# Mixture of experts with sorted tokens: earlier weight requests, a deeper ring for x, stores last in the DMA queue

**Trace summary.** The page is one execution under the profiler, slowest core; times in us unless marked ns, Lnnn a source line. Parts: engine busy times, 40 slices in busy tenths (PEclk is TensorE's granted clock), DMA queues, the critical chain, the costliest instruction groups (busy, mean ns, idle before and its releaser), DMA issues. The chain is left out here.

```text
span 4597.4 us, 66126 instructions
## 1 busy us (share of the span) xinstructions
PE 3898.0 (85%) x25471; PEld 3135.2 (68%) x25535; DVE 2592.5 (56%) x5049; ACT 1878.8 (41%) x3254; POOL 1780.1 (39%) x1583
## 2 busy tenths in 40 slices
PE   5799999977775999699999899998894678998887
PEld 5466666645554888577777777777774567787777
DVE  2577776756665555556566555566553444344454
ACT  0455555545554444333323233333231223455454
POOL 4677667602222555211221111221112334526665
PEclk9899999998887989899999999999897788999999
DMA  4455555531221111100000000000001322523332
GB/s 81 94 116 121 121 121 116 114 78 46 69 69 56 38 42 38 59 10 10 10 10 10 10 19 10 10 10 10 10 14 58 120 97 74 75 90 128 129 123 78
DMA packets 192529, 286.46 MB, mean 62 GB/s; under 512 B 24961, under 2 KB 173512, under 8 KB 183512
## 3 DMA queue, kind: packets, MB, share of 16 engines
q1 hardware_dynamic: 174856, 212.89, 18.5%
q0 software_dynamic: 17360, 69.34, 4.9%
HBM read 190.37 MB, written 93.39 MB: 62 GB/s over the span
## 5 line engine op out<-in xcount | busy, mean ns | idle before, releaser
L594 ACT ACTIVATE att_weights<-att_ps_t 128x512 f32<-128x512 f32 x640 | 369.4, 598 | 220.6 <-PE att_ps_t L852 218.1
L711 DVE TENSOR_REDUCE att_neg_max<-att_ps_s 128x1 f32<-128x512 f32 (+2 forms) x768 | 359.2, 505 | 140.2 <-PE att_ps_s L835 140.1
L83 PE MATMUL moe_ps_out<-moe_w_hi,moe_hid_hi 128*128 128x256 f32 x1056 | 314.4, 298 | 92.6 <-DVE moe_hid_lo L2739 92.6
L2624 ACT ACTIVATE moe_hid<-moe_ps_hid,moe_b_col 128x512 f32<-128x512 f32 x264 | 181.8, 689 | 447.8 <-PE moe_ps_hid L85 440.7
L2739 DVE TENSOR_TENSOR moe_hid_lo<-moe_hid,moe_hid_hi 128x512 fp32r<-128x512 f32 x264 | 207.5, 791 | 211.7 <-ACT moe_hid_hi L2627 211.0
L85 PE MATMUL moe_ps_out<-moe_w_hi,moe_hid_lo 128*128 128x256 f32 x1056 | 308.5, 292 | 0.0
L84 PE MATMUL moe_ps_out<-moe_w_lo,moe_hid_hi 128*128 128x256 f32 x1056 | 308.2, 292 | 0.0
L83 PEld LDWEIGHTS moe_ps_out<-moe_w_hi,moe_hid_hi 128*128 128x128 f32 x1056 | 210.8, 200 | 123.5 <-DVE moe_hid_lo L2739 112.9
L83 PE MATMUL moe_ps_hid<-moe_xT_hi,moe_w_hi 128*128 128x512 f32 x528 | 225.2, 427 | 74.2 <-DVE moe_xT_lo L2722 74.2
L833 PE MATMUL att_ps_s<-att_k_rows,att_q_rows 96*128 96x512 bf16 (+3 forms) x1024 | 271.1, 304 | 18.4 <-DMA att_k_rows<-att_heads 15.3
L850 PE MATMUL att_ps_t<-att_q_rows,att_k_rows 98*128 98x512 bf16 (+3 forms) x1024 | 271.0, 304 | 1.1 <-ACT att_weights L594 1.1
(11 more groups left out here) (381 smaller groups left out, 11918.2 us busy)
## 6 DMA issues: line engine op xcount, KB each, us to landing
att_heads<-att_head_split SPq DMA_DIRECT2D x64, 384.0 KB, 2.5
att_k_rows<-att_heads SPq DMA_DIRECT2D x192, 128.0 KB, 7.1
att_q_rows<-att_heads SPq DMA_DIRECT2D x32, 384.0 KB, 4.6
h<-att_h SPq DMA_DIRECT2D x16, 512.0 KB, 5.7
att_q_rows<-att_heads SPq DMA_DIRECT2D x32, 256.0 KB, 5.4
attended<-att_xb SPq DMA_DIRECT2D x16, 512.0 KB, 3.2
mlp_x<-attended SPq DMA_DIRECT2D x16, 512.0 KB, 6.0
mlp_res<-h SPq DMA_DIRECT2D x16, 512.0 KB, 5.3
```

Of the source, the lines that this page charges most:

```text
L83: pe.matmul(out, w_hi, x_hi, start=first, stop=False, skip_group_check=shared_bank)
L594: act.activation(weights[:, n % PT_SLOTS, :], ps_t[:, n % BANKS_T, :], ACT.Exp).then_inc(exp_done, 1)
L711: done = dve.tensor_reduce(neg_max[:, u % 3, TT * j + qt:TT * j + qt + 1], bank[:, at:at + (qt + 1) * P], AX_X, ALU.max, negate=True)
L2624: act.activation(hid[:, h % RING, :], ps_hid[:, h % RING, :], ACT.Relu, bias=b1_col[:, n % 3, k:k + 1])
```

**Starting point.**

| | us |
|---|---|
| time, median of 3 (lowest, highest) | 4609.86 (4601.97, 4613.41) |
| profiled execution's own time | 4599.19 |
| its span in the trace | 4597.4 |
| mean granted TensorE clock | 0.916 |

**Task.**

```python
def _L1_ffn_ref(x, gate_w, w1, b1, w2, b2, sw1, sb1, sw2, sb2):
    xf = x.reshape(-1, D)
    gate_scores = xf @ gate_w.T
    gate_probs = jax.nn.softmax(gate_scores, axis=-1)
    top1 = jnp.argmax(gate_probs, axis=-1)
    one_hot = jax.nn.one_hot(top1, N_ROUTING, dtype=xf.dtype)
    masked = xf[None, :, :] * one_hot.T[:, :, None]
    h = jax.nn.relu(jnp.einsum('end,edh->enh', masked, w1) + b1[:, None, :])
    expert_out = jnp.einsum('enh,ehd->end', h, w2) + b2[:, None, :]
    routing_output = expert_out.sum(axis=0)
    shared = jax.nn.relu(xf @ sw1 + sb1) @ sw2 + sb2
    return (routing_output + shared).reshape(B, S, D)
...
h = h + _L1_ffn_ref(_layernorm(h, axis=-1), ...)
```

**Modification.**

- The SyncE list: x is loaded into a ring of six sequences (two before) and normalized rows into a ring of four (two before); in the list of a tile, x loads of the tile after next and an expert's table come ahead of the row loads and of the stores of normalized rows.
- Tiles 0 and 1 are turned straight from the normalized rows in SBUF, and no longer from a copy that went through DRAM.
- At the start the identity has its own semaphore; the other constants and the list's pads are no longer waited for ahead of the first statistics and matmuls. The second expert's table is used in tile 3 (tile 2 before).
- In the sorted tiles GpSimd asks for the weights of tile t+2 right behind the part gather, and for its rows after the bias; the scatter waits for each half of the output.

```diff
--- before.py
+++ after.py
@@ -2318,11 +2318,12 @@
     CHUNK = HIDDEN
     CHUNKS = (W1 + W2) // CHUNK
     TURN_AT = (3, 5)
-    CONSTS = 11
+    CONSTS = 9
     PER_TILE = 2
     COUNT_TILE = (SEQS - PER_TILE) // PER_TILE
     LIST_TILE = COUNT_TILE + 5
-    FOR_TABLE = (1, 2)
+    FOR_TABLE = (1, 3)
+    X_RING, XN_RING = 6, 4
 
     with ExitStack() as ctx:
         def sb(name, shape, dt=F32):
@@ -2346,7 +2347,7 @@
         ident, before, ones = sb("ident", [P, P]), sb("before", [P, P]), sb("ones", [P, P])
         counts, rank = sb("counts", [P, 3, SORTED]), sb("rank", [P, NCOL])
         minus_half = sb("minus_half", [P, TT])
-        x1, xn1 = sb("x1", [P, 2, TT, D]), sb("xn1", [P, 2, TT, D])
+        x1, xn1 = sb("x1", [P, X_RING, TT, D]), sb("xn1", [P, XN_RING, TT, D])
         stats, moments = sb("stats", [P, 2, TT, 6]), sb("moments", [P, 2, TT, 2])
         var_eps, rstd = sb("var_eps", [P, 2, TT]), sb("rstd", [P, 2, TT])
         score_work, score = sb("score_work", [P, D]), sb("score", [P, 2, NCOL])
@@ -2371,12 +2372,12 @@
         ps_out = psum("ps_out", [P, 2, TT, D])
         ps_turn = psum("ps_turn", [P, SEQ])
 
-        consts_in, half_set, b2_part, b2_ready = sem("consts_in"), sem("half_set"), sem("b2_part"), sem("b2_ready")
+        consts_in, ident_in, half_set, b2_part, b2_ready = sem("consts_in"), sem("ident_in"), sem("half_set"), sem("b2_part"), sem("b2_ready")
         raw_in, tables_in, raw_hi, raw_lo = sem("raw_in"), sem("tables_in"), sem("raw_hi"), sem("raw_lo")
         b1_copied = sem("b1_copied")
         relu_done, wide_done, other_summed, other_read = sem("relu_done"), sem("wide_done"), sem("other_summed"), sem("other_read")
-        x1_in = [sem(f"x1_in{b}") for b in range(2)]
-        xn_stored = [sem(f"xn_stored{b}") for b in range(2)]
+        x1_in = [sem(f"x1_in{b}") for b in range(X_RING)]
+        xn_stored = [sem(f"xn_stored{b}") for b in range(XN_RING)]
         stats_done, moments_done, eps_added, rstd_done = sem("stats_done"), sem("moments_done"), sem("eps_added"), sem("rstd_done")
         xn_done, score_done = sem("xn_done"), sem("score_done")
         masks_done, counted, placing, placed = sem("masks_done"), sem("counted"), sem("placing"), sem("placed")
@@ -2404,11 +2405,11 @@
 
             return 0 if t < SEQS else t - SEQS + 1
 
-        def wait_in(eng, t, ring, plain, gathered):
+        def wait_in(eng, t, ring, plain, gathered, first=0):
 
             b = t % ring
             if t < SEQS:
-                eng.wait_ge(plain[b], 16 * (t // ring + 1))
+                eng.wait_ge(plain[b], 16 * len([i for i in range(first, t + 1) if i % ring == b]))
             else:
                 eng.wait_ge(gathered[b], 16 * TT * len([i for i in range(SEQS, t + 1) if i % ring == b]))
 
@@ -2417,17 +2418,17 @@
         @block.sync
         def _(sp):
             def load_x1(s):
-                if s >= 2:
-                    sp.wait_ge(xn_done, TT * (s - 1))
-                sp.dma_start(x1[:, s % 2], tiles_of(x_in, s)).then_inc(x1_in[s % 2], 16)
+                if s >= X_RING:
+                    sp.wait_ge(xn_done, TT * (s - X_RING + 1))
+                sp.dma_start(x1[:, s % X_RING], tiles_of(x_in, s)).then_inc(x1_in[s % X_RING], 16)
 
             def store_xn(s):
                 sp.wait_ge(xn_done, TT * (s + 1))
-                sp.dma_start(tiles_of(xn_dram, s), xn1[:, s % 2]).then_inc(xn_stored[s % 2], 16)
+                sp.dma_start(tiles_of(xn_dram, s), xn1[:, s % XN_RING]).then_inc(xn_stored[s % XN_RING], 16)
 
             def load_xg(t):
-                sp.wait_ge(xn_stored[t % 2], 16 * (t // 2 + 1))
-                if t >= 2:
+                sp.wait_ge(xn_stored[t % XN_RING], 16 * (t // XN_RING + 1))
+                if t >= PER_TILE + 2:
                     sp.wait_ge(turned, FB * (t - 1))
                 sp.dma_start(xg[:, t % 2], tiles_of(xn_dram, t)).then_inc(xg_in[t % 2], 16)
 
@@ -2436,10 +2437,17 @@
                     sp.wait_ge(stored[t % 3], 16 * (t // 3))
                 sp.dma_start(pg[:, t % 3], tiles_of(x_in, t)).then_inc(pg_in[t % 3], 16)
 
+            def load_expert(e):
+                sp.wait_ge(raw_lo, CHUNKS)
+                sp.wait_ge(b1_copied, 1)
+                if e:
+                    sp.wait_ge(other_summed, e)
+                sp.dma_start(raw[:, :], expert_table[e * P:(e + 1) * P, :]).then_inc(tables_in, 16)
+
             load_x1(0)
+            sp.dma_start(raw[:, :], shared_table).then_inc(raw_in, 16)
+            sp.dma_start(ident[:, :], ident_dram).then_inc(ident_in, 16)
             load_x1(1)
-            sp.dma_start(raw[:, :], shared_table).then_inc(raw_in, 16)
-            sp.dma_start(ident[:, :], ident_dram).then_inc(consts_in, 16)
             for e in range(2):
                 sp.dma_start(gates[:, e, :], gate_w[e].partition_broadcast(P)).then_inc(consts_in, 16)
             for e, b in enumerate((sb2, b2[0], b2[1])):
@@ -2448,32 +2456,28 @@
             sp.dma_start(ones[:, :], before_dram[1]).then_inc(consts_in, 16)
             sp.dma_start(counts[:, :, :], counts_dram.rearrange("p (k j) -> p k j", k=3)).then_inc(consts_in, 16)
             sp.dma_start(rank[:, :], rank_dram).then_inc(consts_in, 16)
+            load_pg(0)
+            for s in range(PER_TILE, 2 * PER_TILE):
+                load_x1(s)
             sp.dma_start(list_dram.rearrange("(a b) c -> a (b c)", b=P), pads_dram).then_inc(pads_in, 16)
-            sp.wait_ge(pads_in, 16)
-            sp.sem_inc(consts_in, 16)
             store_xn(0)
             store_xn(1)
-            load_xg(0)
-            load_pg(0)
-            load_xg(1)
 
             for t in range(SEQS):
                 if t + 1 < SEQS:
                     load_pg(t + 1)
-                if t <= COUNT_TILE - 1:
-                    load_x1(PER_TILE * t + 2)
-                    load_x1(PER_TILE * t + 3)
+                for s in range(PER_TILE * (t + 2), PER_TILE * (t + 3)):
+                    if s < SEQS:
+                        load_x1(s)
                 if t + 1 in FOR_TABLE:
-                    sp.wait_ge(raw_lo, CHUNKS)
-                    sp.wait_ge(b1_copied, 1)
-                    if t:
-                        sp.wait_ge(other_summed, 1)
-                    sp.dma_start(raw[:, :], expert_table[t * P:(t + 1) * P, :]).then_inc(tables_in, 16)
-                if t <= COUNT_TILE - 1:
-                    store_xn(PER_TILE * t + 2)
-                    store_xn(PER_TILE * t + 3)
-                if t + 2 < SEQS:
+                    load_expert(FOR_TABLE.index(t + 1))
+                if t + 2 < SEQS and t:
                     load_xg(t + 2)
+                for s in range(PER_TILE * (t + 1), PER_TILE * (t + 2)):
+                    if s < SEQS:
+                        store_xn(s)
+                if t == 0:
+                    load_xg(2)
                 if t == LIST_TILE:
                     sp.wait_ge(listed, 16 * NCOL)
                     sp.dma_start(token_rows[0:SLOTS, :], list_dram.rearrange("(a b) c -> a (b c)", b=P)).then_inc(rows_in, 16)
@@ -2485,24 +2489,20 @@
         def _(pool):
             pool.memset(minus_half[:, :], -0.5).then_inc(half_set, 1)
             pool.wait_ge(half_set, 1)
-            pool.wait_ge(consts_in, 16 * CONSTS)
-            pool.tensor_tensor(b2_sum[:, :], b2_all[:, 0, :], b2_all[:, 1, :], ALU.add).then_inc(b2_part, 1)
-            pool.wait_ge(b2_part, 1)
-            pool.tensor_tensor(b2_sum[:, :], b2_sum[:, :], b2_all[:, 2, :], ALU.add).then_inc(b2_ready, 1)
-            pool.wait_ge(b2_ready, 1)
-
             def norm(s):
-                b = s % 2
+                b, xr, xnr = s % 2, s % X_RING, s % XN_RING
                 pool.wait_ge(moments_done, TT * (s + 1))
                 pool.tensor_scalar(var_eps[:, b], moments[:, b, :, 1], LN_EPS, None, ALU.add).then_inc(eps_added, 1)
                 pool.wait_ge(eps_added, s + 1)
                 pool.tensor_tensor(rstd[:, b], var_eps[:, b], minus_half[:, :], ALU.pow).then_inc(rstd_done, 1)
                 pool.wait_ge(rstd_done, s + 1)
-                if s >= 2:
-                    pool.wait_ge(xn_stored[b], 16 * (s // 2))
-                    pool.wait_ge(score_done, 2 * TT * (s - 1))
+                if s >= XN_RING:
+                    pool.wait_ge(xn_stored[xnr], 16 * (s // XN_RING))
+                    pool.wait_ge(score_done, 2 * TT * (s - XN_RING + 1))
+                    if s < XN_RING + PER_TILE:
+                        pool.wait_ge(turned, FB * (s - XN_RING + 1))
                 for t in range(TT):
-                    pool.tensor_scalar(xn1[:, b, t, :], x1[:, b, t, :], moments[:, b, t, 0:1], rstd[:, b, t:t + 1],
+                    pool.tensor_scalar(xn1[:, xnr, t, :], x1[:, xr, t, :], moments[:, b, t, 0:1], rstd[:, b, t:t + 1],
                                        ALU.subtract, ALU.mult).then_inc(xn_done, 1)
 
             def add_bias(t):
@@ -2543,20 +2543,25 @@
```

(58 more changed lines are left out.)

**Forecast.** The prediction took TensorE's pace, 27 us a tile, as the bound in the mixture phase. Terms of 78 (tiles 1 to 6), 20 (start) and 20 us (sorted tiles) sum to 118 us less: 4492 us, range 4465 to 4530.

**After the run.** Change in run time: -2.6%.

The changed kernel takes 4492.23 us (median of 4, 4485.79 to 4495.58) against 4611.64 us for the kernel before in the same rounds: a ratio of 0.974, 95% interval 0.9715 to 0.9764, or 119 us less. The span of its profiled execution is 4493.5 us, the mean granted clock 0.923.

A forecast was written before the change was run, and what follows sets the result against it.

The forecast's parts named there:

- the start: Mixture start to tile 0: no DRAM trip or constants wait, shared weights set it; about 15 us earlier, 5 in tile 0.
- tiles 1 to 6: Mixture tiles 1 to 6: x a tile ahead gives 28 us a tile, 7 for two sums: 175 us, 78 less.
- the sorted tiles: Last 16 mixture tiles: earlier request removes most of ScalarE's wait for gathered weights; 28.2 to 27 us a tile, 20 less.
- the floor: Sorted tiles: the 27 us a tile they were to fall to, from 28.2 each.
- The forecast's rival: Mixture: 4 MB early loads delay constants and stores, VectorE stands in scores, no tile shorter; 15 us lost, 4625 us; slower 0.02.
- The second table: Tile 2 of the mixture: the second expert's table no longer holds it up; no separate size, within the 78 us.

**Why the total was right and two of its terms were not.**

**The total.** The prediction was 118 us less, 4492 us; measured were 119 us less and 4492.2 us. That it agrees to a microsecond is luck: of its three terms the start was near, tiles 1 to 6 were put 26 us too large and the sorted tiles 20 us too small, and the two errors cancel.

**The cause of the gain.** The mixture phase fell by 116 us in the trace, in three places: its first stretch, up to the end of tile 0, by 23 us; tiles 1 to 6 by 52; the sixteen sorted tiles by 40. The engines did the same work in each. What was removed is time in which TensorE stood behind a late transfer, and the half clock that followed: in tiles 1 to 6 VectorE waited 47.8 us for x, and TensorE 49.4 us for the low parts of the hidden rows that stand behind x in VectorE's list (a low part is what the rounded high part of a value leaves over). The first wait went away and the second fell to 4.2 us. In the sorted tiles ScalarE waited 84.8 us for weights; that went away too, and TensorE's wait for those low parts fell from 31.3 to 9.5 us. Two parts were tested by undoing them alone: with x asked for in its own tile again the kernel took 4533.0 us, about 40 more than changed; with the rows of the sorted tiles asked for ahead of the weights again it took 4529.5 us, also about 40 more. The 23 us of the start were not undone in a run; they are read from the two traces.

**The start (forecast 20 us less, measured 23).** The size was near and the mechanism right in the main. The step was that tiles 0 and 1 no longer wait for normalized rows to go to DRAM and back, nor the norm for pads and constants, so that the shared weights set the start: 15 us earlier, and 5 us less in tile 0. The first full matmul comes 20 us after the phase begins (3558.8 after 3538.4), where it came 42 us after it (3567.7 after 3526.0), so 21 us are in front of it and only 2 behind. The traces show two shares of the way to the first transposition, which is 24 us shorter: the first statistics begin 10 us earlier without the constants, and the transposition comes 0.1 us after the norm and not 11 us. What sets the start now is not quite the weights: they landed at 3547.9, and x of the second sequence, asked for behind them, at 3549.3. VectorE's statistics for it stand ahead of the split of the weights, and that split ahead of the low part that the first matmul needs.

**Tiles 1 to 6 (forecast 78 us less, measured 52).** The mechanism was right and the size too large. VectorE's wait for x went away entirely, and undoing only the early x gave back 38 of the 52 us. The forecast was that with x there a tile ahead VectorE and GpSimd both fit under 27 us a tile, so that a tile takes 28. That step failed: sums of busy time (20 and 17 us a tile) say nothing about order. In the changed kernel a chain of 22 us still runs inside each tile: statistics, two norms of GpSimd, then the second sequence's scores. VectorE stands in those scores, and behind them in its list comes the low part of the turned input that the next tile's first matmul needs. TensorE waited 27.6 us for it in the six tiles before the change and waits 33.7 us after it, 5.6 us a tile, and resumes at half clock. With only those of the scores moved that stood ahead of the low part (four products of 0.43 us a tile), and nothing taken away, tiles 1 to 6 fell from 201 to 166 us and the kernel to 4447.3 us. This is less than the 175 us that the prediction wanted for them: TensorE's pace was judged well, the order of VectorE's list was not.

**Sorted tiles (forecast 20 us less, measured 40).** The mechanism was right and the size too small. The step that was mis-sized was the floor: the forecast took 28.2 us a tile as what there was and 27 as the floor, both averages, the second of a stretch that itself had four tiles of 27 to 29 us. The trace of the kernel before had sorted tiles of 26.0 us and of 31 to 33 in turn. The short ones were the floor: fifteen tiles of 26.0 us and a last one of 20.7, which has no next tile to prepare, make the 411 us that were measured. In a long tile ScalarE stood 7.6 us until the table landed; TensorE idled 2.6 and 3.1 us and ran part of the tile at half clock. Asked for 8 to 9 us earlier, the table is there, no tile is long, and the granted clock is 1.00. The order of the weights alone did it: with them first but the bias behind the row requests, the kernel took 4495.9 us, as much as changed within the measurement.

**Clock.** With the weights late, TensorE idled for 4.1 us in one tile and then had a granted clock of 0.50 for the next four. The Trainium skill, "TensorE: Matmul & The Clock Gate", section "Part 1: The HAM clock gate", describes this as a gate with two levels, 1.2 and 2.4 GHz, of which activity releases the higher; the trace agrees, 0.50 and 1.00 being the plateaus. The prediction has no term for the clock. The same matmuls were busy 13 us less in tiles 1 to 6 (176 to 163) and 17 us less in the sorted tiles (395 to 379), so by this count about a quarter of the first gain and two fifths of the second is clock and not idle time.

**What could have made it slower.** The forecast's rival was that 4 MB of early loads would hold up constants and stores while VectorE still stands in scores, with no tile shorter. Its first half did not happen: the constants stand ahead of the early loads in SyncE's list, x landed 4.5 us after the phase began, and tile 0 ended 23 us earlier. Its second half did: VectorE still stands in scores until the norm is done, and that is what kept tiles 1 to 6 above their forecast.

**The second table.** The forecast gave its move from tile 2 to tile 3 a share. Undone alone it made tile 2 9 us longer and tile 3 5 us shorter, 3.6 us over the phase in the trace, and 4496.7 us in time: not told apart from the changed kernel. The effect of the stores' place in the queue was not tried alone. About 14 us of the 52 in tiles 1 to 6 remain with these and with the deeper ring of normalized rows, undivided.

**What to carry to other kernels.**

When a stage is held by a late transfer, look at single tiles and not at the stage's mean: the shortest tile of the trace is a floor that the kernel has reached, and what the long ones have in front of TensorE is the gain to hope for, idle time and the slower clock behind it. Before taking a floor from busy sums, read the list of each in-order engine for an instruction that waits for a side job and stands ahead of one that the main path needs; moving it behind can be free, as it was here (4492 to 4447 us). Ask first for the transfer that takes longest and is needed first (here a 2 MB table that takes 8 us, ahead of four row gathers that cost GpSimd 1.3 us each).

**What the runs showed of the hardware.**

A subtraction and a score product on VectorE stretched until a GpSimd operation beside them was over. A low part of the hidden rows (`hid_lo`), otherwise 0.69 us, took 2.96 us beside a bias addition of 2.35 us, and a score product, otherwise 0.43 us, took 2.55 us beside one of 2.34 us:

```profile
3752.91 2.55 DVE L2666 CUSTOM_DVE_ANT_0 moe_score_work<-moe_xn,moe_gates 128x256 f32<-128x256 f32 x1 [1.05 <-POOL moe_xn L2505]
...
3752.85 2.34 POOL L2513 TENSOR_TENSOR moe_pg<-moe_pg,moe_b_sum 128x1024 f32<-128x1024 f32 x1
```

The Trainium skill, "SBUF — State Buffer", section "SBUF: two separate sides", says that a VectorE operation with two SBUF inputs and a GpSimd operation that reads SBUF exclude each other for a whole instruction; these rows agree, VectorE's operation ending 0.27 us after GpSimd's here and 0.55 us after it in the other case. In this tile of the changed kernel that adds about 2 us to the chain in front of the next tile's first matmul.
